# Count windows stored by node and then by block, with one-hot columns split by half, in a graph network kernel on one core

**Trace summary.** The page is one execution under the profiler, slowest core; times in us unless marked ns, Lnnn a source line. Parts: engine busy times, 40 slices in busy tenths (PEclk is TensorE's granted clock), DMA queues, the critical chain, the costliest instruction groups (busy, mean ns, idle before and its releaser), DMA issues.

```text
span 327.0 us, 10318 instructions
## 1 busy us (share of the span) xinstructions
PE 317.4 (97%) x3878; PEld 245.6 (75%) x3878; DVE 232.1 (71%) x632; ACT 167.1 (51%) x370; POOL 5.0 (2%) x20
## 2 busy tenths in 40 slices
PE   5999999999999999999999999999999999999994
PEld 3999999999999999999974554554564545545663
DVE  7999989999999999999686964404408246145154
ACT  2888767789788798797722331321322311211212
POOL 6000000000000000000000000000000000000000
PEclk9999999999999999999999999999999999999999
DMA  6300000000000000000021111111011112220111
GB/s 217 114 4 2 2 4 10 2 5 10 4 2 9 3 6 8 5 5 6 5 59 24 28 26 24 27 24 29 12 22 24 26 28 58 52 56 28 33 45 37
DMA packets 22087, 8.88 MB, mean 27 GB/s; under 512 B 16671, under 2 KB 21652, under 8 KB 22036
## 3 DMA queue, kind: packets, MB, share of 16 engines
q1 hardware_dynamic: 21748, 8.10, 10.1%
q10 hardware_dynamic: 288, 0.07, 0.1%
HBM read 3.02 MB, written 1.60 MB: 14 GB/s over the span
## 4 chain that ended last, share of the span: by engine, by line
PE 93%; ACT 3%; issue 1%; DVE 1%; POOL 1%; ACTq 0%; DVEq 0%; POOLq 0%
PE ps L1114 40%; PE ps L1092 20%; PE ps L1012 19%; PE ps L1187 4%; PE ps L1168 4%; PE ps L1064 2%; ACT counts L952 2%; PE ps L1144 2%; PE ps L1019 1%; PE ps L1029 1%; POOL iota L815 1%; PE ps L1199 1%; ACT scaled L895 1%; PE ps L1049 0%; DVE stats L1519 0%
## 5 line engine op out<-in xcount | busy, mean ns | idle before, releaser
L1114 PE MATMUL ps<-counts,table 128*128 128x512 f16 (+3 forms) x785 | 134.0, 329 | 0.0
L952 ACT CAST counts<-ps 128x494 f32 x208 | 107.0, 576 | 26.3 <-PE ps L1012 25.0
L1114 PEld LDWEIGHTS ps<-counts,table 128*128 128x128 f16 x785 | 63.9, 97 | 65.1 <-issue 0.4
L1092 PE MATMUL ps<-table,counts 128*128 128x128 f16 x1200 | 81.9, 219 | 0.0
L1092 PEld LDWEIGHTS ps<-table,counts 128*128 128x128 f16 x1200 | 67.8, 97 | 0.0
L1012 PE MATMUL ps<-hot 128*128 128x143 f16 (+1 forms) x560 | 59.9, 232 | 0.4 <-issue 0.4
L1408 DVE TENSOR_TENSOR hot<-iota,edges 128x1100 f16<-128x1100 f16 x70 | 50.6, 723 | 0.0
L1012 PEld LDWEIGHTS ps<-hot 128*128 128x128 f16 x560 | 48.1, 101 | 1.0 <-DVE hot L1408 0.5
L1401 DVE TENSOR_TENSOR hot<-iota,edge_rows 128x768 f16<-128x768 f16 x70 | 38.5, 550 | 1.9 <-PE ps L1049 1.5
L1019 PE MATMUL ps<-window_hot,hot 128*128 128x19 f16 x280 | 38.8, 178 | 0.0
L895 ACT ACTIVATE scaled<-ps,rdeg 128x128 f32<-128x128 f32 (+1 forms) x74 | 21.4, 372 | 22.0 <-PE ps L1168 22.0
(11 more groups left out here) (146 smaller groups left out, 318.9 us busy)
## 6 DMA issues: line engine op xcount, KB each, us to landing
edge_rows<-table SPq DMA_TRANSPOSE x54, 2.3
table<-x_turned SPq DMA_DIRECT2D x1, 832.0 KB, 8.0
out<-new_first SPq DMA_DIRECT2D x3, 256.0 KB, 2.6
table<-x_turned SPq DMA_DIRECT2D x1, 512.0 KB, 6.5
out<-hot SPq DMA_DIRECT2D x2, 256.0 KB
window_hot<-table SPq DMA_TRANSPOSE x23, 2.3
iota<-table SPq DMA_TRANSPOSE x21, 2.3
counts<-counts SPq DMA_DIRECT2D x6, 53.0 KB
```

The source lines that it names most:

```text
L952: nc.scalar.copy(A[:, HALVES[half], bass.ds(bases[group % 8], GROUP_W)], window(group, half)).then_inc(copied[half], 1)
L1092: last = nc.tensor.matmul(ps[:, sums_bank(q), at:at + P], A[:, b, tile * P:(tile + 1) * P], table0[:, b, which, :], start=k == at == 0, st ...
L1114: last = nc.tensor.matmul(ps[:, sums_bank(q), 0:nodes], table[:, b, which, :], A[:, b, at:at + nodes], start=b == which == 0, stop=b + 1 = ...
```

**Old kernel.**

| what | before |
|---|---|
| median of 3 executions | 328.52 us (328.52 to 328.93) |
| span of the profiled execution | 327.0 us |
| TensorE matmuls busy | 317.4 us (97%) |
| VectorE busy | 232.1 us (71%) |
| ScalarE busy | 167.1 us (51%) |
| granted TensorE clock | 1.000 |

**Reference program.**

```python
def _L0_gnn_ref(node_states, edge_index, edge_type_ids, W_self, b_self, W_msg, b_msg, rel_emb):
    rel_vec = rel_emb[rel_ids]
    msg = (node_states[src] + rel_vec) @ W_msg.T + b_msg
    agg = segment_sum(msg, dst) / max(deg, 1)
    return node_states @ W_self.T + b_self + agg

def sage_conv(x, src, dst, W_l, W_r, b, num_nodes):
    agg = segment_mean(x[src], dst, num_nodes)
    return agg @ W_l.T + b + x @ W_r.T

x = _layernorm(x + _L0_gnn_ref(...))
h = swish(sage_conv(x, ..., W1_l, W1_r, b1, n))
x = _layernorm(x + sage_conv(h, ..., W2_l, W2_r, b2, n))
```

**Patch.** The one-hot columns of "block and place" were ordered by block, then place (column = 11 x block + place). They are now split in two parts: the first 13 blocks in columns 0 to 142 and the other 12 in columns 143 to 274, and inside a part the order is place, then block (13 x place + block, or 12 x place + block - 13). The PSUM window of each half has the same order, node by node with its 13 or 12 blocks beside each other. So a count product reads its columns as one run and writes 143 or 132 neighbouring fp32 columns, where it wrote 13 or 12 runs of 11. The product that carries a tile's overflow into the next window writes 13 or 12 neighbours. The type products write every 12th column. ScalarE reads the window with the block as the outer loop, so with a step of 13 or 12 elements. The register with the place now steps by 13 or 12 elements. VectorE computes the new column number with three more small operations for each of the two spans of groups (64 and 352 columns). The compares of `one_hots`, still for one group at a time, are as before.

```diff
-REL_C = (BLOCKS - 1 - HALVES[1].start) * GROUP_W
+FORE, AFT = (half.stop - half.start for half in HALVES)
+REL_BLOCK = AFT - 1
...
         def window(group, half):
             count = HALVES[half].stop - HALVES[half].start
             return ps[:, 2 * (group % RING) + half, 0:count * GROUP_W].rearrange(
-                "p (b w) -> p b w", w=GROUP_W)
+                "p (w b) -> p w b", b=count)
 
         def relations(group):
-            return ps[:, 2 * (group % RING) + 1, REL_C:REL_C + GROUP_W]
+            return window(group, 1)[:, :, REL_BLOCK]
...
                     nc.scalar.copy(A[:, HALVES[half], bass.ds(bases[group % 8], GROUP_W)],
-                                   window(group, half)).then_inc(copied[half], 1)
+                                   window(group, half).rearrange("p w b -> p b w")
+                                   ).then_inc(copied[half], 1)
...
             def blocks_of(tile, half):
-                return row(tile, M_AT, TILE_C).rearrange("p (b w) -> p b w", w=TILE_W)[
-                    :, HALVES[half], :]
+                return row(tile, M_AT + (0, FORE * TILE_W)[half], (FORE, AFT)[half] * TILE_W)
...
                     return nc.tensor.matmul(
-                        window(group, half)[:, :, at[t]], row(tiles[t], LOW_AT, P),
+                        window(group, half)[:, at[t], :], row(tiles[t], LOW_AT, P),
                         blocks_of(tiles[t], half), start=group == half == t == 0,
                         stop=t == GROUP - 1, skip_group_check=True)
...
                     nc.tensor.matmul(
-                        window(then, half)[:, :, 0:1], row(tiles[-1], LOW_AT, P),
-                        next_hot[:, group // NEXT % 2, HALVES[half], group % NEXT].unsqueeze(2),
+                        window(then, half)[:, 0, :], row(tiles[-1], LOW_AT, P),
+                        next_hot[:, group // NEXT % 2, HALVES[half], group % NEXT],
                         start=True, stop=False, skip_group_check=True)
...
-            STEPS = 9
+            STEPS = 12
...
+            def find_aft(part, span):
+                dve.wait_ge(prep, ready_made(part)["block"])
+                nc.vector.tensor_scalar(by_tile(aft_i)[:, span], by_tile(block_i)[:, span],
+                                        HALVES[1].start, None, ALU.is_ge).then_inc(prep, 1)
...
                 nc.vector.scalar_tensor_tensor(by_tile(edge[:, PLACED, :])[:, span],
-                                               by_tile(block_i)[:, span], float(TILE_W),
-                                               by_tile(offset_i)[:, span], ALU.mult, ALU.add
+                                               by_tile(offset_i)[:, span], float(FORE),
+                                               by_tile(block_i)[:, span], ALU.mult, ALU.add
                                                ).then_inc(prep, 1)
+
+            def find_lead(part, span):
+
+                nc.vector.scalar_tensor_tensor(by_tile(aft_i)[:, span],
+                                               by_tile(offset_i)[:, span],
+                                               -float(FORE * (TILE_W - 1)),
+                                               by_tile(aft_i)[:, span], ALU.add, ALU.mult
+                                               ).then_inc(prep, 1)
+
+            def find_moved(part, span):
+                dve.wait_ge(prep, ready_made(part)["lead"])
+                nc.vector.tensor_tensor(by_tile(edge[:, PLACED, :])[:, span],
+                                        by_tile(edge[:, PLACED, :])[:, span],
+                                        by_tile(aft_i)[:, span], ALU.subtract
+                                        ).then_inc(prep, 1)
```

More of the change, by code:

```diff
@@ L249, in gnn_program @@
         lists = whole.bitcast(I32).rearrange("p (b w) -> p b w", b=BLOCKS)
-        src_i, dst_i, type_i, block_i, first_i, start_i, offset_i = (
-            lists[:, block, WIDTH // 2 - TILES:WIDTH // 2] for block in range(7))
+        src_i, dst_i, type_i, block_i, first_i, start_i, offset_i, aft_i = (
+            lists[:, block, WIDTH // 2 - TILES:WIDTH // 2] for block in range(8))
         hot_slots = (hot[:, 0], hot[:, 1], room[:])
@@ L1283, in ready_made @@
                 return {name: 1 + STEPS * part + k + 1 for k, name in enumerate(
-                    ("start", "from_base", "next_node", "block", "offset", "row", "placed",
-                     "next_block", "second_row"))}
-            STEPS = 9
+                    ("start", "from_base", "next_node", "block", "aft", "offset", "row", "placed",
+                     "lead", "next_block", "second_row", "moved"))}
+            STEPS = 12
             def find_base(part, span):
@@ L1367, in _ @@
             find_block(0, first_span)
+            find_aft(0, first_span)
             find_offset(0, first_span)
@@ L1370, in _ @@
             find_placed(0, first_span)
+            find_lead(0, first_span)
             find_next_block(0, first_span)
             find_second_row(0, first_span)
+            find_moved(0, first_span)
             dve.wait_ge(type_step, 2)
-            dve.wait_ge(prep, ready_made(0)["second_row"])
+            dve.wait_ge(prep, ready_made(0)["moved"])
             dve.wait_ge(constants, 6)
@@ L1378, in one_hots @@
                 if group == FIRST:
-                    dve.wait_ge(prep, ready_made(1)["second_row"])
+                    dve.wait_ge(prep, ready_made(1)["moved"])
                     dve.wait_ge(type_step, 4)
@@ L1683, in _ @@
                     find_block(1, other_span)
+                    find_aft(1, other_span)
                 elif group == 12:
@@ L1689, in _ @@
                     find_placed(1, other_span)
+                    find_lead(1, other_span)
                     find_next_block(1, other_span)
@@ L1692, in _ @@
                     find_second_row(1, other_span)
+                    find_moved(1, other_span)
                 if group in LOWS:
```

**Effect.** The kernel needs nearly the same time, 0.27% more.

The changed kernel takes 329.58 us (median of 20 runs) where the kernel before takes 328.91 us on the same occasions (20 runs). The ratio is 1.0027, 95% interval 1.0015 to 1.0040: slower by a quarter of a per cent. The prediction of 325.6 us had the wrong sign; the time lies inside its range.

What follows compares the result with a forecast made beforehand. TensorE was taken to bound the counting stage: 328.5 us, less 3.3 us for shorter count-product writes, plus 0.3 us for VectorE's added operations, gave 325.5 us. The forecast was 325.6 us, range 322.5 to 330.0 us.

Steps and rivals of the forecast that it cites:

- the step that called VectorE's operations hidden: VectorE's added operations, together about 1.6 us, charged at only 0.3 us because its one-hots are ready before TensorE takes them.
- a lead of "more than 1 us": Between VectorE and TensorE, from 6 to 38 us: one-hots are ready more than 1 us before TensorE takes them.
- The step that sized the gain: TensorE's eight count products a group: 3 to 6 ns saved on each, some 0.035 us a group, 95 groups, 3.3 us.
- a floor: TensorE's overflow product already costs only 30 ns to the next start; type products stay there too, so no gain.
- The step that named register work as a risk, and kept it out of the sum: More register work on TensorE's queue, or ScalarE's strided read, could give about 332 us; slower had a chance of 0.25.
- The steps that held: ScalarE's copies with a step stay at 590 ns; TensorE's type products stay at the 30 ns floor, strided or not.

**Why the prediction of a gain failed.**

The prediction was that TensorE's count products, which write one run instead of 12 or 13, would save 3.3 us, and that VectorE's added operations (three for each of two spans of groups) would cost 0.3 us, as VectorE's lead would hide the rest. (The forecast of 325.6 us is 0.1 us above its own sum.) Measured, the change made the kernel slower by 0.27% (ratio 1.0027, 1.0015 to 1.0040).

**The main cause is the step that called VectorE's operations hidden.** They cost 1.6 us. With them left out the changed kernel took 328.13 us against 329.20 us of the kernel before (ratio 0.9977), which is a gain. With operations of the same sizes alone added to the old kernel it took 330.10 us (ratio 1.0034). The traces, read at the start of TensorE's last product, say the same: 1.63 us lost by them in the changed kernel, 1.13 us in the old one. The prediction set 1.6 us of work against a lead of "more than 1 us"; even by its own numbers that left up to 0.6 us. And the lead had to be read at the one group that matters, group 15 (counted from 0). From the start of a group's last product for counting to the first of the next group TensorE takes 0.8 to 1.2 us in groups 0 to 13, but 0.14 us behind group 14, which has only two aggregation products there. So group 15's compares were ready at 32.54 us and its products started at 33.15 us: a lead of 0.6 us, where groups 1 to 14 have 1.0 to 2.4 us. With the change they are ready at 33.76 us, TensorE starts at 33.82 us, and by group 17 it is 1.20 us late where it had been 0.34 us early at group 14.

**Why nothing absorbed it.** VectorE is busy all but without a pause from 6 to 38 us (31.97 of 32 us in the kernel before), so the one-hots of group 15 come at a time set by the sum of its own work: the 0.42 us of the first span are still there, and with two of the second span's operations they are 1.22 us at group 15, with the third 1.64 us at group 16. The row of the stretch in the kernel before shows how near VectorE was to setting the pace: 11.97 us of 12, TensorE 11.92 us (us, PE, PEld, DVE, ACT, POOL, PEclk, DMA, GB/s).

```profile
28.00:40.00 12.00, 11.92 (x212) 11.75 (x209) 11.97 (x28) 8.96 (x19) 0.00 (x0) 1.00 0.01 3
```

The same point swallows gains: whatever TensorE wins before group 15, it can keep no more than its 0.6 us there. With the operations left out TensorE was 0.86 us ahead of the kernel before at group 14 (0.49 us of that from the start, where executions differ in when group 1 begins, 9.7 to 10.5 us in the six profiled ones), then waited for group 15's compares and was 0.45 us ahead at group 17.

The Trainium skill, in "Perfetto Trace Analysis", section "Identifying the Most-Contended Engine", takes VectorE's occupancy as a fair measure and TensorE's matmul busy share as a poor one, in place of which it puts the share of peak arithmetic and the weight loads' busy share. In the stretch from 28 to 40 us VectorE is busy for 11.97 us in both kernels, and the weight loads for 11.75 us before and 10.22 us after. The trace agrees for the changed kernel, whose chain runs through VectorE there; in the kernel before, where VectorE ranks first by 0.2 us, the chain still ran through TensorE. Over the whole span of the kernel before they are 71% and 75%, so that the ranking of the whole span hides that stretch.

**The step that sized the gain had too large a term, and looked for it at the wrong products.** The layout free of both costs (no added operations, and the place taken as it is, not multiplied) took 326.75 us, ratio 0.9938: 2.0 us, not 3.3 us. The prediction multiplied 0.035 us a group by 95 groups. Of the 86 groups from group 17 on, 12 are groups in which TensorE waits or its products follow each other late in every kernel, and these gave nothing; the other 74, called quiet here, gave 0.028 us each. And that the group's gain came near is in part luck. The prediction took 3 to 6 ns off the step behind each of the eight count products, and nothing off the step of about 30 ns behind the six small ones (type and overflow), which it held to be a floor. The traces have the reverse: 1.0 ns behind each count product (64.6 to 63.6 ns, mean of 38 odd groups), together 8 ns a group, and 4.1 ns behind each small one (30.9 to 26.8 ns), together 25 ns. That the change of layout brings this is shown, as the same steps stand in every kernel with the new layout (26.7 to 26.9 ns) and not in the two with the old one (30.9 and 31.1 ns). Why it falls behind the small products is open: the type products among them write with a step now, so it is not their own write that got simpler.

The Trainium skill, in "TensorE: Matmul & The Clock Gate", section "Wait — 56ns, not 53.3ns?", has N / 2.4 GHz and about 2.5 ns more from one warm matmul to the next. By this, an estimate, 132 columns take 57.5 ns. The trace differs by 4 ns: with the place not multiplied, a product of 132 columns is followed by the next one after 61.6 ns (mean of 38 odd groups), at a granted clock of 1.00 from 60 to 80 us; the measurement decides. The prediction had expected 57 ns.

**The step that named register work as a risk, and kept it out of the sum, missed a term of 1.3 to 1.6 us.** With the place as it is instead of 13 or 12 times the place the changed kernel went from a ratio of 1.0027 to 0.9978. The number of instructions that turn a register into the address of a product is the same; each gives one intermediate result more. In most groups this does not show. In 14 of the 36 quiet groups that load registers it does: in one looked at, two steps of 0.09 us between count products become 0.13 and 0.14 us, and the section takes 0.77 us instead of 0.67 us. That is what kept the gain of the steady groups at 0.007 us each.

**The steps that held.** ScalarE's copy takes 590 ns with a step of 13 elements in PSUM as without it. The type products, which write with a step of 12 elements, are 4 ns longer in their own time (177 to 181 ns), but this costs nothing from start to start.

The sum of what was measured, by the ratios: 2.0 us of gain, less 1.3 us for the multiply (0.9938 to 0.9977), less 1.6 us for the three operations (0.9977 to 1.0027), is 0.9 us slower; the medians differ by 0.7 us. By the starts of TensorE's last product it is 2.4, 1.3 and 1.6 us, and 0.6 us slower; of the 2.4 us, 0.5 us are there by group 17.

What stays open is why the products fall late in only 14 of the 36 quiet groups that load registers. That the multiplied place is the cause is shown by taking the multiply away: the late groups fell from 14 to 3. This edit also moved the products to other PSUM columns, but the odd groups took 0.670 us either way. How the multiply delays the products is not shown, as neither the loads nor the number of address instructions was varied.

**What to carry to other kernels.**

The lead of one engine over another is a number for every group, not an average: look for the smallest one, which lies where the follower has least work of its own, and set added work against that. Work put on an engine that is busy without a pause arrives in full at that point, even in small pieces. And when a layout changes under addresses that come from registers, count the address arithmetic on the pacing engine's queue: a step other than 1 took away more than half of what the better write pattern gave. Price a small product by what the step behind it does when its neighbours change, and not as a floor: here most of the gain fell there.

**What the runs showed of the hardware.**

I had not expected that one more intermediate result in each of the six address instructions of a group, some 620 in all, would cost 1.3 to 1.6 us (2 to 3 ns each on average) on an engine whose matmuls are busy 20.00 of 20 us from 60 to 80 us. The busy row doesn't show it, as matmul records overlap. It is seen only from start to start, as steps of 0.13 to 0.14 us instead of 0.09 us, in groups ahead of which registers are loaded (14 of 36).

A product that writes 132 or 143 neighbouring fp32 columns in PSUM was 5 and 4 ns shorter (229 to 224 ns, 232 to 228 ns) than one that writes them in 12 or 13 runs of 11. From start to start it gained 1 ns, and the products of 12 to 19 columns between them 4 ns each (30.9 to 26.8 ns).

The same last 5 us, from TensorE's last product to the end, took 4.6 to 4.8 us in four profiled executions and 5.8 to 5.9 us in two. That is more than the change itself did, and a reason to compare such kernels at an event ahead of the end.
